# Two chained attention layers on eight cores: the last piece of g split in two, a small VectorE difference moved, TensorE's repeated waits dropped

**Profiler page.** One profiled execution on the slowest core, in us unless ns is written; L12 is line 12 of the kernel. 1 busy time (PEld: TensorE's weight loads), 2 busy tenths in 40 slices (PEclk: granted clock), 3 DMA queues, 4 the chain that ended last, 5 costly groups with the idle time before them and its releaser, 6 DMA issues.

```text
span 68.1 us, 1378 instructions; the slowest of 8 cores (67.4 to 68.1 us)
## 1 busy us (share of the span) xinstructions
PE 64.3 (94%) x476; PEld 60.6 (89%) x476; DVE 43.3 (64%) x103; ACT 38.9 (57%) x85; POOL 8.0 (12%) x18
## 2 busy tenths in 40 slices
PE   5999999989999999999999999999999999999940
PEld 5988898978999999999998999999888999999930
DVE  1007699998986409990299547911998869957050
ACT  3507768193253496557785759678737656636300
POOL 6804254930000000000000000000000000000000
PEclk9999999999999999999999999999999999999999
DMA  0762810000000000000000000000000000021202
GB/s 0 180 208 41 337 45 0 0 0 10 0 0 0 0 0 0 0 0 10 5 5 0 0 0 0 0 10 0 0 0 0 0 0 10 0 87 67 77 0 77
DMA packets 1812, 1.99 MB, mean 29 GB/s; under 512 B 205, under 2 KB 1678, under 8 KB 1806
## 3 DMA queue, kind: packets, MB, share of 16 engines
q1 hardware_dynamic: 1662, 1.84, 8.5%
q10 hardware_dynamic: 144, 0.07, 0.5%
HBM read 1.38 MB, written 0.52 MB: 28 GB/s over the span
## 4 chain that ended last, share of the span: by engine, by line
PE 89%; DVE 6%; ACT 1%; issue 1%
PE acc L446 39%; PE nat L382 11%; PE st L421 6%; PE st L419 5%; PE st L417 5%; PE nat L485 5%; PE acc L334 3%; PE post L465 3%; PE post L393 2%; DVE first_max L642 2%; PE nat L393 2%; PE post L446 2%; PE post L457 2%; PE post L353 1%; DVE phi_one L617 1%; DVE res L713 1%
## 5 line engine op out<-in xcount | busy, mean ns | idle before, releaser
L540 ACT ACTIVATE probs<-st 128x512 f32<-128x512 f32 x32 | 19.1, 597 | 13.7 <-PE st L419 8.8
L642 DVE TENSOR_REDUCE part_max<-nat 128x1 f32<-128x512 f32 x28 | 18.4, 685 | 2.1 <-PE nat L382 1.7
L446 PE MATMUL acc<-g_val,probs 128*128 128x129 f32 x128 | 17.1, 276 | 0.3 <-ACT probs L540 0.3
L446 PEld LDWEIGHTS acc<-g_val,probs 128*128 128x128 f32 x128 | 16.1, 191 | 1.0 <-issue 0.5
L446 PE MATMUL acc<-v_val,probs 128*128 128x129 f32 x112 | 15.3, 275 | 0.0
L446 PEld LDWEIGHTS acc<-v_val,probs 128*128 128x128 f32 x112 | 13.9, 191 | 0.2
L417 PE MATMUL st<-theta,phi 128*128 128x256 f32 x32 | 9.0, 302 | 0.0
L419 PE MATMUL st<-theta_max,phi_one 65*128 65x256 f32 x30 | 7.8, 283 | 0.0
L421 PE MATMUL st<-q,k 128*128 128x256 f32 x32 | 7.1, 304 | 0.0
L382 PE MATMUL nat<-k,q 128*128 128x512 f32 x16 | 6.5, 446 | 0.0
L728 DVE TENSOR_TENSOR hid<-hid_f,hid 64x256 fp32r<-64x256 f32 x4 | 1.7, 422 | 7.0 <-ACT hid_f L507 7.0
(11 more groups left out here) (91 smaller groups left out, 86.4 us busy)
## 6 DMA issues: line engine op xcount, KB each, us to landing
x_sb<-x_dram SPq DMA_DIRECT2D x4, 128.0 KB, 2.9
xt<-x_turned_dram SPq DMA_DIRECT2D x1, 512.0 KB, 3.2
out_dram<-res SPq DMA_DIRECT2D x3, 128.0 KB, 1.8
w_late<-late_dram SPq DMA_DIRECT2D x1, 192.0 KB, 3.4
out_dram<-res SPq DMA_DIRECT2D x2, 64.0 KB, 1.7
w_first<-w_dram ACTq DMA_DIRECT2D x1, 68.0 KB, 2.7
w_value<-value_dram SPq DMA_DIRECT2D x1, 65.0 KB
```

The costliest lines, as they stand in the source:

```text
L446: last = mm(sums_of(n, c), probs[t, u][:, i, chunk(c)], value[:, 2 * u + i, :], start=clears, stop=u == units[-1] and i == 1, skip_group_c ...
L540: run(probs[t, u][:, :, :], st[n % 2][:, :].rearrange("p (m n) -> p m n", m=2), ACT.Exp).then_inc(probs_ready, 1)
L642: vec.reduce_max(to, nat[NAT_RING["nat", n]][:, :], AX.X, negate=negate).then_inc(part_max_ready, 1)
```

**Old kernel.**

| | before |
|---|---|
| median of 3 runs | 70.1 us (70.02 to 71.9) |
| the profiled execution's own time | 69.94 us |
| its span, slowest core (all cores 67.4 to 68.1) | 68.1 us |
| PE busy | 64.3 us, 94% of the span |
| PE weight loads (PEld) busy | 60.6 us, 89% |
| VectorE (DVE) busy | 43.3 us, 64% |
| ScalarE (ACT) busy | 38.9 us, 57% |
| GpSimd (POOL) busy | 8.0 us, 12% |
| chain that ended last | PE 89%, DVE 6%, ACT 1%, issue 1% |
| granted TensorE clock | 1.0 on every core |

**Task.**

```python
# x: (8, 128, 32, 32) float32; one image is (C=128, N=1024)
# layer 0 (CI = 64)
phi    = einsum('dc,bcn->bdn', w_phi, xf) + b_phi[:, None]
theta  = einsum('dc,bcn->bnd', w_theta, xf) + b_theta
g      = einsum('dc,bcn->bnd', w_g, xf) + b_g
attn   = softmax(einsum('bnd,bdm->bnm', theta, phi), axis=-1)      # 1024 x 1024
y      = einsum('bnm,bmd->bnd', attn, g)
x1     = einsum('cd,bnd->bcn', w_mask, y) + b_mask[:, None] + x
# layer 1 (Ck = 16)
q      = w1b @ relu(w1a @ x1 + b1a) + b1b
k      = w2b @ relu(w2a @ x1 + b2a) + b2b
S      = softmax(einsum('bcn,bcm->bnm', q, k), axis=-1)            # 1024 x 1024
out    = x1 + einsum('bcm,bnm->bcn', x1, S)
```

**Patch.** It does three things. The last piece of g (512 pixels, four chunks) is computed as two chunks ahead of unit 1's scores and two behind them. The difference `own_first` on VectorE moves behind two more maxima. TensorE no longer waits for semaphore values that an earlier instruction of its own stream has already waited for, directly or through another engine.

```diff
@@ -47,7 +47,7 @@
 
 STEPS = [
     ("st", 0, 0), ("g", 0), "nat", ("g", 1), "nat", ("values", 0, 0), ("negmax", 0, 1), "nat", "nat", ("g", 2),
-    ("st", 0, 1),
+    ("st", 0, 1), ("rest_of_g", 2),
     ("st", 0, 2), ("values", 0, 1), "nat", "nat",
     ("st", 0, 3), ("values", 0, 2), ("combine", 1, 0), ("negmax", 1, 0), "nat", ("values", 0, 3),
     ("st", 1, 0), "nat",
@@ -344,14 +344,23 @@
                 mm(post[ring][:, P:2 * P], bias(B_G).to_broadcast([P, P]),
                    w_value[:, W_MASK:W_MASK + P], start=True, stop=True).then_inc(made["fold"], 1)
 
+            def g_chunks(p, some):
+                ring, first = POST_RING["g", p], PIECES[p].start // P
+                for c in some:
+                    last = mm(post[ring][:, chunk(c)], x_sb[:, chunk(first + c)], w_gm[:, :], start=True, stop=True)
+                return last
+
             def g_values(p):
-                ring = POST_RING["g", p]
-                pe.wait_ge(fold_ready, 1)
-                take(post_left[ring], (g_ready, p + 1))
-                first, stop = PIECES[p].start // P, PIECES[p].stop // P
-                for c in range(first, stop):
-                    last = mm(post[ring][:, chunk(c - first)], x_sb[:, chunk(c)], w_gm[:, :], start=True, stop=True)
-                last.then_inc(made["g"], 1)
+                if p == 0:
+                    pe.wait_ge(fold_ready, 1)
+                take(post_left[POST_RING["g", p]], (g_ready, p + 1))
+                if p < 2:
+                    g_chunks(p, range(2)).then_inc(made["g"], 1)
+                else:
+                    g_chunks(p, range(2))
+
+            def rest_of_g(p):
+                g_chunks(p, range(2, 4)).then_inc(made["g"], 1)
 
             def nat_of_unit(u):
                 ring = NAT_RING["nat", u]
@@ -367,17 +376,20 @@
                 layer, c, h = NAT[n]
                 ring = NAT_RING["nat", n]
                 take(nat_left[ring], (part_max_ready, n + 1))
+
                 if layer == 0:
-                    pe.wait_ge(theta_max_ready, piece_of(c // 2) + 1)
-                    for p in (0, 1) if h == 0 else (2,):
-                        pe.wait_ge(phi_one_ready[p], 1)
+                    if h == 0 and c in (2, 4):
+                        pe.wait_ge(theta_max_ready, piece_of(c // 2) + 1)
+                    if (c, h) == (0, 1):
+                        pe.wait_ge(phi_one_ready[2], 1)
                     queries, keys = theta_max, phi_one
                 else:
+
                     t = QUARTERS + c // 2
-                    pe.wait_ge(k_lo_ready, 2 * h + 2)
-                    pe.wait_ge(q_lo_ready, t - QUARTERS + 1)
-                    if t in HALVED and h == 1:
-                        pe.wait_ge(*placed(t, 0))
+                    if (c, h) in ((0, 0), (0, 1)):
+                        pe.wait_ge(k_lo_ready, 2 * h + 2)
+                    if h == 0 and c % 2 == 0:
+                        pe.wait_ge(q_lo_ready, t - QUARTERS + 1)
                     queries, keys = q, k
                 mm(nat[ring][:, :], queries[:, chunk(c)], keys[:, half(h)], start=True, stop=True).then_inc(nat_ready, 1)
 
@@ -395,16 +407,17 @@
 
             def st_scores(t, u):
                 n = ST[t, u]
-                pe.wait_ge(*placed(t, run_of(t, u)[0][1]))
+                (_, h), units = run_of(t, u)
+                if u == units[0]:
+                    pe.wait_ge(*placed(t, h))
                 if t < QUARTERS:
-                    pe.wait_ge(theta_hi_ready, piece_of(t) + 1)
+                    if u == 0 and t < 3:
+                        pe.wait_ge(theta_hi_ready, piece_of(t) + 1)
+                        pe.wait_ge(theta_lo_ready, piece_of(t) + 1)
                     if (t, u) == (0, 0):
                         pe.wait_ge(theta_first_ready, 1)
-                    pe.wait_ge(theta_lo_ready, piece_of(t) + 1)
-                    if t == 0:
+                    if t == 0 and u < 3:
                         pe.wait_ge(phi_lo_ready, piece_of(u) + 1)
-                else:
-                    pe.wait_ge(k_lo_ready, u + 1)
                 if n > 1:
                     pe.wait_ge(probs_ready, n - 1)
                 elif n == 1:
@@ -433,10 +446,9 @@
 
                         for semaphore, value in projection_left(2 * n):
                             pe.wait_ge(semaphore, value)
-                if t < QUARTERS:
+
+                if t == 0 and u < 3:
                     pe.wait_ge(g_ready, piece_of(u) + 1)
-                else:
-                    pe.wait_ge(x1t_ready, 2 * u + 2)
                 pe.wait_ge(probs_ready, ST[t, u] + 1)
                 value = g_val if t < QUARTERS else v_val
                 for c in range(2):
@@ -459,7 +471,8 @@
 
             def conv(t):
                 ring = POST_RING["conv", t]
-                pe.wait_ge(late_loaded, 16)
+                if t == 0:
+                    pe.wait_ge(late_loaded, 16)
                 pe.wait_ge(x1_ready, t + 1)
                 take(post_left[ring], (hid_f_ready, t + 1))
                 mm(post[ring][:, :QUART], w_late[:, W_CONV:W_CONV + P], x1[:, quart(t)],
@@ -480,7 +493,8 @@
                 mm(post[ring][:, :QUART], w_qk[:, :P], hid[:, quart(t)], start=True, stop=True).then_inc(made["q"], 1)
 
             part = {"nat": nat_scores, "negmax": spread_negmax, "st": st_scores, "values": values, "turn": turn,
-                    "conv": conv, "k": keys_of_second, "q": queries_of_second, "g": g_values}
+                    "conv": conv, "k": keys_of_second, "q": queries_of_second, "g": g_values,
+                    "rest_of_g": rest_of_g}
             for _ in range(WARM_UP):
                 mm(nat[0][:, 0:P], zeros, zeros, start=True, stop=True)
             pe.wait_ge(first_loaded, 16)
@@ -755,6 +769,7 @@
                     theta_low(1)
                     phi_low(2)
                     theta_low(2)
+                if (name, *of) == ("max", FIRST_UNITS + 3):
                     own_first()
                 if (name, *of) == ("combine", 1, 0):
                     dve.wait_ge(wqk_rounded, 1)
```

**After the run.** The edit hardly moved the run time (-0.38%).

| | before | after |
|---|---|---|
| median of 12 runs | 70.1 us | 69.83 us |
| ratio of the fast runs, 95% interval | | 0.9962 [0.9947, 0.9976] |
| instructions in the span, slowest core | 1378 | 1290 |
| VectorE busy | 43.3 us | 42.9 us |
| TensorE busy | 64.3 us | 64.4 us |

What follows compares the result with a forecast made beforehand. The prediction took TensorE to bound the kernel (chain of waits 89% PE). It summed 70.1 - 0.44 (scores sooner) - 0.15 (dropped waits) = 69.5 us, range 69.1 to 70.0.

Steps and rivals of the forecast that it cites:

- The hole: TensorE at 14.30 us: unit 1's values could start at 13.84 but wait for unit 1's exponential, which runs 13.55 to 14.15.
- The size of that term: Unit 1's scores, with half of g ahead, start about 0.44 us sooner, near 12.35; about 0.45 us of wait goes.
- the dropped waits: TensorE's repeated waits, long satisfied: dropping them was put at 0.15 us.
- The second path: Second nat matmul waits 0.19 us for VectorE's maximum; moving the difference brings it to 15.10 from 15.54, keeping 0.44 us.
- The price of the difference: VectorE's difference, moved behind the two maxima, should cost about 0.16 us there; it took 0.48 us before.
- A smaller slip: VectorE's combine of quarter 1 would be ready near 16.7, ahead of TensorE.
- the few groups with 0.1 us extra: TensorE keeps 0.11 to 0.12 us per matmul across nearly all repeated waits; few groups show 0.1 us extra.
- The sum: Whole kernel: 70.1 - 0.44 - 0.15 = 69.5 us.
- The strongest way to a slower kernel: Later difference holds ACT at the factor; unit 3's exponential comes late, TensorE stalls about 0.5 us more, 70.6 us.

**Why the prediction was right and wrong.**

**The hole was read rightly.** The prediction said that TensorE idled before unit 1's values (the product with g) for unit 1's exponential, because all eight matmuls of g's last piece stood ahead of unit 1's scores. In the trace after, that wait (0.30 us) is gone and the values start 0.23 us earlier relative to g (14.07 instead of 14.30).

**The size of that term was not: this is the step that failed.** It said that the scores would start 0.44 us sooner, directly behind the half of g, since their inputs would be ready at 12.21 us. The inputs were (12.22), and the scores still came 0.22 us later than that (12.57 instead of 12.35): their weight load stood 0.32 us behind the end of VectorE's low part of theta, which frees the PSUM bank that they are written to. The main cause is the order of waits in TensorE's program: the wait for that low part, the last to come true, stands fourth of six, ahead of two waits (for low and high parts of phi) that have long been true. With the order alone changed, so that it stands last, the load came 0.11 to 0.12 us behind that end, and the distance from the first matmul of g's last piece to the last four matmuls of the kernel fell from 52.61 to 52.40 us (before the change: 52.85). With four of the six waits dropped it fell to 52.42. With theta's low part taken off the scores' path altogether it fell to 52.40. So with the order put right nearly all of the 0.44 us was there: 0.45 us of distance, of which the dropped waits had brought 0.03 by themselves. The change as written collected 0.24.

A page of the Trainium skill fits this: "Perfetto Trace Analysis", in "Per-engine timelines", has a sequencer-only instruction hold the sequencer while it waits for its semaphore, whereas a matmul waits in a queue behind the sequencer. "Identifying Dependency Chains" adds that an instruction that waits for several engines may get extra wait instructions ahead of it. If only the last wait travels with the load, what stands behind a held wait is handled after its release. The run with the other order and the run with two waits agree; no run shows the queue itself or the order of the compiled waits, and this reading is an inference. Nor is it a rule for every place: unit 0's scores have four waits behind the held one in the source too, the one for ScalarE's placed row, and their load came only 0.07 us behind that row, in the kernel after as before (here after, core 6, 7.71 + 0.36 = 8.07 to 8.14):

```profile
7.71 0.36 ACT L567 CAST theta_first<-post 1x256 fp32r<-1x256 f32 x1 [0.37 <-PE post L405]
...
8.14 0.19 PEld L430 LDWEIGHTS st<-theta,phi 128*128 128x128 f32 x1
```

What sets the two places apart stays open.

**The second path was read rightly.** The prediction said that the gain would be swallowed by the second nat matmul (the product for the row maxima), which waits for VectorE's maximum, if the small difference (`own_first`) were not moved behind two maxima. With g split alone, that wait grew from 0.19 to 0.41 us and the kernel took the time of before (0.9986 [0.9964, 1.0009]). With the difference moved alone, VectorE idled 0.55 us for the nat matmul, and again nothing was won (1.0004 [0.9981, 1.0026]). Two paths were tied to within hundredths of a microsecond at the transposed row of quarter 1, which TensorE starts at 17.25. VectorE's combine (the reduction of the maxima to `negmax`) ends at 17.18; TensorE has started its eight matmuls of unit 2's values at 16.35 and, at 0.11 us each, could go on at about 17.24. These lines are of the kernel before, core 2:

```profile
16.35 1.06 PE L446 MATMUL acc<-g_val,probs 128*128 128x129 f32 x8
...
17.02 0.16 DVE L657 TENSOR_REDUCE negmax<-part_max 128x2 fp32r<-128x4 f32 x1
...
17.25 0.41 PE L393 MATMUL nat<-ident,negmax 128*128 128x128 f32 x2
```

Behind the first matmul of g's last piece this row's matmul comes after 5.27 us before, 5.26 with g split alone, 5.25 with the difference moved alone, and 5.02 in the changed kernel, 0.25 us less. No run joined the two with all waits kept; the dropped waits alone left it where it was (5.28).

**The price of the difference** was called 0.16 us at its new place; it was 0.15. Before, it took 0.48 us and ended with GpSimd's addition. On all eight cores of the kernel before and of the two runs that left the difference in its old place, it ended 0.01 to 0.03 us behind that addition. It took 0.48 to 0.50 us on all of these but one: where the addition had waited 0.73 us for its input, it took 1.12 us. So the move also frees TensorE from the time at which this input lands, which the prediction did not count. By the Trainium skill's "SBUF — State Buffer", "Who interferes with whom", a VectorE instruction with two SBUF inputs contends with a GpSimd instruction that reads SBUF, and the later one waits; the traces agree.

**A smaller slip** is that VectorE's combine of quarter 1 would be ready near 16.7, ahead of TensorE. It ended at 16.95 and was the later of the two: its maxima wait for the nat matmuls, which came 0.23 us earlier instead of 0.44. TensorE's own path (values of unit 2, 15.99 instead of 16.35) had gained 0.36 us, and waited. With the order of the waits put right, the combine ended 4.78 to 4.79 us behind the first matmul of g's last piece; counted from 11.98 that is 16.77, so this slip follows in the main from the first.

**The dropped waits failed as a term.** The prediction gave 0.15 us to them. Dropped alone, with 88 instructions fewer, they brought 0.03 us of distance and a ratio of 0.9995 [0.9975, 1.0015]. The prediction had itself seen that TensorE keeps 0.11 to 0.12 us per matmul across them, and still gave them the few groups with 0.1 us extra; those stayed (for one, the matmul of line 474 to that of line 480 before: 46.72 to 46.92; the same pair after: 46.49 to 46.69). The sum promised 0.6 us and 0.27 came: 0.2 us of the gap from the held wait, 0.12 us from this term.

The strongest way to a slower kernel, that the later difference would hold ScalarE at the factor, cost nothing: ScalarE idled 0.30 us there, and unit 3's exponential was still done (16.79) before its values were started (17.51).

**What to carry to other kernels.**

Look at every place where two engines reach a point together, and price a change by the later of the two paths; two edits that bring next to nothing alone (here 0.05 and 0.00 us) may bring 0.24 us together (0.03 of it from the dropped waits). Where an instruction has several waits, try the one that comes true last at the end: at unit 1's scores that was worth 0.2 us, more than dropping waits that had long been satisfied (88 instructions, 0.03 us). Read the readiness of an input off the distance to the consumer's first load (0.12 or 0.32 us here), not off the producer's end.

**What the runs showed of the hardware that was not expected.**

- Waits of TensorE that had long been satisfied were almost free here: 88 instructions, 0.03 us. At unit 1's scores, waits behind one that holds cost 0.2 us between VectorE's end and TensorE's first weight load (0.32 us against 0.11 to 0.12 us). At unit 0's scores, with four waits behind the held one in the source, the load came 0.07 us behind the release.
- A VectorE difference of 128 x 2 elements took 0.48 to 0.50 us, once 1.12 us, beside GpSimd's addition, always until 0.01 to 0.03 us behind the addition's end, and 0.15 us where the addition was over. Two maxima read from PSUM took 1.29 us partly beside that addition (kernel after) and 1.27 us behind it (kernel before).
